# Routing of tokens to experts by index lists built on TensorE, gathers in the expert stage, and a joined combination

## What was changed

The queues in DRAM are gone. The gate stage stores each normalized row once, to `z_d`, in token order. For each token choice it computes its place in the expert's list as a column (`cf`) and a lane (`q`), makes one-hot rows of both in bf16 (the column of up to 288 by VectorE, the lanes times the tile number and times the row number by VectorE for six of a group's eight token columns and by GpSimd for two), and TensorE multiplies them into two PSUM accumulators, which at the end hold, for each of 128 lanes and 288 list columns, the tile and the row of the token listed there. VectorE spreads the one-hots of two groups before between the steps of the current group. Loops are unrolled, the projection reads `x_all` directly and not by way of loads, ScalarE normalizes, and GpSimd adds the kept rows. The arithmetic of `plan` and the conversion of the lists run at the end of the gate stage, in the same block. In the expert stage GpSimd gathers the rows of a tile by its part of the list, five tiles ahead, in six buffers, with list parts held for eight tiles; ident and gain stay loaded from before. The combination is the end of the experts' block: SyncE waits for the last scatters and goes on.

```diff
-REGION = TOKENS + SLOTS
+SUB = SLOTS // P
+SPAN = SUB * ((TOKENS + SLOTS - 1) // SLOTS)
+LIST = EXPERTS * SPAN
+LIST_ALL = LIST + 2 * SUB
...
-def dispatch(nc, d, h, x_all, kept_d, queue_d, keep):
-def plan(nc, d, queue_d, keep, shares, table):
+def dispatch(nc, d, h, x_all, kept_d, z_d, keep):
...
+                for g in range(GROUPS):
+                    b = g % 2
+                    sp.wait_ge(z_done, 4 * g + 4)
+                    rows = z_d[512 * g:512 * g + 512, :].rearrange("(t p) c -> p t c", p=P)
+                    sp.dma_start(rows[:, :, 0:C], z[b][:, :, :]).then_inc(z_sent[b], 16)
+                    sp.dma_start(rows[:, :, C:2 * P], z[b][:, :, P:C]).then_inc(z_sent[b], 16)
+                    if g + 2 < GROUPS:
+                        keep_rows(g + 2)
+                sp.wait_ge(z_sent[0], 32 * (GROUPS // 2 + 1))
+                sp.wait_ge(z_sent[1], 32 * (GROUPS // 2))
...
+                def total(g):
+                    b = g % 2
+                    pool.wait_ge(hk_in[b], 16 * (g // 2 + 1))
+                    pool.wait_ge(xp_done, 4 * g + 4)
+                    pool.tensor_tensor(h[:, 4 * g:4 * g + 4, :], hk[b][:, :, :], xp[b][:, :, :], ALU.add).then_inc(sum_done, 1)
+                def lane_hots(g):
+                    b = g % 2
+                    pool.wait_ge(q_done, g + 1)
+                    pool.wait_ge(prep, 4)
+                    if g > 1:
+                        pool.wait_ge(list_done, g - 1)
+                    for i in range(ON_VECTOR, 8):
+                        at = q[b][:, i // 2, i % 2:i % 2 + 1]
+                        pool.tensor_scalar(tile_lane[b][:, i, :], lanes[:, :], at, entry[:, 4 * g + i // 2, i % 2:i % 2 + 1],
+                                           ALU.is_equal, ALU.mult).then_inc(pool_lane, 1)
+                        pool.tensor_scalar(row_lane[b][:, i, :], lanes[:, :], at, lane,
+                                           ALU.is_equal, ALU.mult).then_inc(pool_lane, 1)
+                for g in range(GROUPS):
+                    total(g)
+                    if g > 0:
+                        lane_hots(g - 1)
+                lane_hots(LAST)
...
+                def put_hots(g, *part):
+                    b = g % 2
+                    dve.wait_ge(place, 4 * g + 4)
+                    dve.wait_ge(q_done, g + 1)
+                    dve.wait_ge(prep, 4)
+                    if g > 1:
+                        dve.wait_ge(list_done, g - 1)
+                    for i in part:
+                        if i < ON_VECTOR:
+                            at = q[b][:, i // 2, i % 2:i % 2 + 1]
+                            dve.tensor_scalar(tile_lane[b][:, i, :], lanes[:, :], at, entry[:, 4 * g + i // 2, i % 2:i % 2 + 1],
+                                              ALU.is_equal, ALU.mult).then_inc(lane_done, 1)
+                            dve.tensor_scalar(row_lane[b][:, i, :], lanes[:, :], at, lane,
+                                              ALU.is_equal, ALU.mult).then_inc(lane_done, 1)
+                        dve.tensor_scalar(by_expert(hot_col[b][:, i, :])[:, :, 0:width(g)], by_expert(columns[:, :])[:, :, 0:width(g)],
+                                          cf[b][:, i // 2, i % 2:i % 2 + 1], None, ALU.is_equal).then_inc(col_done, 1)
...
+                def split_slots(g):
+                    dve.wait_ge(prod_done, 2 * g + 2)
+                    dve.tensor_reduce(sl[:, :, :], prod[:, :, :, :], AX_X, ALU.add).then_inc(sl_done, 1)
+                    dve.wait_ge(sl_done, g + 1)
+                    if g == LAST:
+                        dve.tensor_tensor(si[:, :, :], sl[:, :, :], pad, ALU.add).then_inc(place, 1)
+                    else:
+                        dve.tensor_copy(si[:, :, :], sl[:, :, :]).then_inc(place, 1)
+                    dve.wait_ge(place, 4 * g + 2)
+                    dve.tensor_scalar(ci[:, :, :], si[:, :, :], 7, None, ALU.arith_shift_right).then_inc(place, 1)
+                    dve.wait_ge(place, 4 * g + 3)
+                    if g > 1:
+                        dve.wait_ge(col_done, 8 * (g - 1))
+                    dve.tensor_copy(cf[g % 2][:, :, :], ci[:, :, :]).then_inc(place, 1)
+                    dve.wait_ge(place, 4 * g + 4)
+                    if g > 1:
+                        dve.wait_ge(lane_done, 2 * ON_VECTOR * (g - 1))
+                        dve.wait_ge(pool_lane, 2 * (8 - ON_VECTOR) * (g - 1))
+                    dve.scalar_tensor_tensor(out=q[g % 2][:, :, :], in0=cf[g % 2][:, :, :], scalar=-float(P), in1=sl[:, :, :],
+                                             op0=ALU.mult, op1=ALU.add).then_inc(q_done, 1)
...
+                for g in range(1, GROUPS):
+                    add(g)
+                    if g > 1:
+                        earlier(g - 1)
+                    statistics(g)
+                    if g > 1:
+                        put_hots(g - 2, 0)
+                    moments(g)
+                    if g > 1:
+                        put_hots(g - 2, 1)
+                    variance(g)
+                    if g > 1:
+                        put_hots(g - 2, 2)
+                    inverse(g)
+                    logit(g - 1)
+                    if g > 1:
+                        put_hots(g - 2, 3)
+                    center(g)
+                    choose(g - 1)
+                    if g > 1:
+                        put_hots(g - 2, 4)
+                    mark(g - 1)
+                    if g > 1:
+                        put_hots(g - 2, 5, 6, 7)
+                    slots(g - 1)
+                    split_slots(g - 1)
+                earlier(LAST)
+                logit(LAST)
+                put_hots(LAST - 1, 0, 1, 2, 3)
+                choose(LAST)
+                put_hots(LAST - 1, 4)
+                mark(LAST)
+                dve.tensor_tensor(diff[:, :], v8[:, :, 1], v8[:, :, 0], ALU.subtract).then_inc(diff_done, 1)
+                put_hots(LAST - 1, 5, 6, 7)
+                slots(LAST)
+                split_slots(LAST)
+                earlier(GROUPS)
+                put_hots(LAST, *LAST_ORDER)
...
+                dve.wait_ge(rank_done, GROUPS + 1)
+                at = say(dve.tensor_copy(counts[:, :], lg_rk[:, 128:128 + EXPERTS]))
...
+                dve.wait_ge(list_done, GROUPS)
+                hole = say(dve.scalar_tensor_tensor(out=empty[:, :], in0=tile_list[:, 0:LIST], scalar=0.5,
+                                                    in1=wide[:, P + LIST:P + 2 * LIST], op0=ALU.is_lt, op1=ALU.mult))
...
+                no = say(dve.scalar_tensor_tensor(out=entry_no[:, :], in0=tile_list[:, 0:LIST], scalar=float(P),
+                                                  in1=row_part[:, :], op0=ALU.mult, op1=ALU.add))
...
+                say(dve.scalar_tensor_tensor(out=list_to[:, 0:LIST], in0=entry_no[:, :], scalar=-float(P), in1=empty[:, :],
+                                             op0=ALU.add, op1=ALU.add))
...
+                late_done = say(dve.scalar_tensor_tensor(out=late[:, :], in0=entry_no[:, :], scalar=-float(P), in1=late[:, :],
+                                                         op0=ALU.add, op1=ALU.subtract))
...
+                say(dve.tensor_scalar(list_from[:, 0:LIST], late[:, :], 0.0, None, ALU.max))
...
+                at = say(dve.tensor_tensor(table[:, 1, :], base[:, :], surplus_col, ALU.add))
...
+                def project(g):
+                    for k in range(4):
+                        half = 2 * g + k // 2
+                        if half > 2:
+                            pe.wait_ge(xp_done, 2 * (half - 2))
+                        for s in range(2):
+                            mm = pe.matmul(acc[half % 3][:, 256 * (k % 2):256 * (k % 2) + C],
+                                           x_all[:, s, 512 * g + P * k:512 * g + P * k + P], wp[:, s, :],
+                                           start=(s == 0), stop=(s == 1))
+                        mm.then_inc(acc_done, 1)
...
+                def enlist(g):
+                    b = g % 2
+                    order = ORDER if g < LAST else LAST_ORDER
+                    for n, i in enumerate(order):
+                        pe.wait_ge(col_done, 8 * g + n + 1)
+                        if i < ON_VECTOR:
+                            pe.wait_ge(lane_done, 2 * ON_VECTOR * g + 2 * i + 2)
+                        else:
+                            pe.wait_ge(pool_lane, 2 * (8 - ON_VECTOR) * g + 2 * (i - ON_VECTOR) + 2)
+                        hot = by_expert(hot_col[b][:, i, :])[:, :, 0:width(g)]
+                        final = g == LAST and n == 7
+                        pe.matmul(by_expert(tile_list[:, 0:LIST])[:, :, 0:width(g)], tile_lane[b][:, i, :], hot, start=False, stop=final)
+                        mm = pe.matmul(by_expert(row_list[:, 0:LIST])[:, :, 0:width(g)], row_lane[b][:, i, :], hot, start=False, stop=final)
+                    mm.then_inc(list_done, 1)
...
+                for g in range(GROUPS):
+                    if g + 1 < GROUPS:
```

(180 more changed lines are left out.)

645 lines of the change are left out of this document (289 added, 356 removed).

## What the kernel has to compute

```python
x = x + a                                   # a: attention output after its projection
h2 = _layernorm(x, ln2_g, ln2_b)
t = h2.reshape(-1, d)                       # 4416 tokens, d = 192
logits = t @ gate_w.T + gate_b              # 8 experts
top_val, top_idx = jax.lax.top_k(logits, 2)
score = jax.nn.softmax(top_val, axis=-1)
cw = jnp.zeros((T, E), t.dtype).at[jnp.arange(T)[:, None], top_idx].add(score)
for e in range(E):                          # hidden size 768
    he = jax.nn.gelu(t @ w1[e].T + b1[e], approximate=False)
    ye = he @ w2[e].T + b2[e]
    out = out + cw[:, e:e + 1] * ye
return x + out.reshape(b, n, d)             # and the outer residual, from kept_d
```

## Where the time went without the edit

| | |
|---|---|
| median of 3 runs | 1309.54 us (1302.02 to 1311.72) |
| profiled execution: own time / span | 1315.54 / 1313.8 us |
| PE busy, whole span | 1052.9 us (80%) |
| DVE / ACT / POOL busy | 780.2 / 649.4 / 448.5 us |
| mean granted TensorE clock | 0.87 |

### One profiled run, no edit

How to read it: one execution, slowest core, us unless ns; L and a number is a source line. 1 busy time by engine, 2 the same in 40 slices (tenths; PEclk the granted TensorE clock), 3 DMA queues, 4 the chain that set the end, 5 groups by cost and what they waited for, 6 DMA issues and landing times. The chain is left out here.

```text
span 1313.8 us, 30310 instructions
## 1 busy us (share of the span) xinstructions
PE 1052.9 (80%) x10339; PEld 940.7 (72%) x10339; DVE 780.2 (59%) x2523; ACT 649.4 (49%) x1338; POOL 448.5 (34%) x581
## 2 busy tenths in 40 slices
PE   5846899999997669999999588620899999999960
PEld 5735777887876557788787477510899999999950
DVE  5456488868865866777777466712444444444427
ACT  0132477757753726777776221210656565555520
POOL 5716566746710032222221046640122222222220
PEclk8967899969986879999999766755899999999985
DMA  9934777756631265665665244415788888888819
GB/s 255 174 80 113 158 160 168 164 128 139 146 68 45 74 162 136 148 146 134 144 149 107 55 132 126 123 48 128 218 244 238 239 241 249 223 231 247 246 58 310
DMA packets 144145, 208.62 MB, mean 159 GB/s; under 512 B 39610, under 2 KB 107322, under 8 KB 143868
## 3 DMA queue, kind: packets, MB, share of 16 engines
q1 hardware_dynamic: 131356, 186.63, 55.6%
q0 software_dynamic: 9024, 18.53, 5.3%
q10 hardware_dynamic: 3616, 1.55, 0.6%
HBM read 144.22 MB, written 55.34 MB: 152 GB/s over the span
## 5 line engine op out<-in xcount | busy, mean ns | idle before, releaser
L708 DVE TENSOR_REDUCE qkv_w_mt_ps<-qkv_w_s_ps 69x6 f32<-69x414 f32 x256 | 150.9, 590 | 120.2 <-PE qkv_w_s_ps L820 120.1
L1570 POOL DMA_INDIRECT y_scratch<-moe_y,moe_place x84 | 80.8, 962 | 270.1 <-DVE moe_y L1637 257.9
L820 PE MATMUL qkv_w_s_ps<-qkv_w_ks,qkv_w_qs 96*69 96x140 f32 x1536 | 163.6, 244 | 8.7 <-DMA qkv_w_ks<-parts_scratch 7.2
L1683 PE MATMUL moe_down<-moe_w,moe_ht 128*128 128x192 f32 x1008 | 170.6, 326 | 0.0
L607 ACT ACTIVATE qkv_w_qs<-qkv_w_mt_ps,qkv_w_parity 24x414 fp32r<-24x414 f32 x256 | 140.1, 594 | 58.5 <-PE qkv_w_mt_ps L844 52.4
L1683 PEld LDWEIGHTS moe_down<-moe_w,moe_ht 128*128 128x128 f32 x1008 | 162.8, 190 | 0.0
L1602 ACT ACTIVATE moe_ht<-moe_up,moe_b 128x256 f32<-128x256 f32 x252 | 105.4, 473 | 113.5 <-PE moe_up L1674 111.2
L820 PEld LDWEIGHTS qkv_w_s_ps<-qkv_w_ks,qkv_w_qs 96*69 96x69 f32 x1536 | 124.9, 146 | 36.4 <-issue 6.7
L624 ACT ACTIVATE qkv_w_pt<-qkv_w_st_ps 69x414 f32<-69x414 f32 x256 | 128.1, 513 | 13.0 <-PE qkv_w_st_ps L853 9.9
L1617 DVE TENSOR_TENSOR moe_lo<-moe_raw,moe_hi 128x768 fp32r<-128x768 f32 x42 | 40.2, 958 | 156.3 <-ACT moe_hi L1584 156.3
L853 PE MATMUL qkv_w_st_ps<-qkv_w_qs,qkv_w_ks 128*69 128x140 f32 x768 | 103.8, 246 | 22.2 <-ACT qkv_w_qs L607 22.2
(11 more groups left out here) (235 smaller groups left out, 2560.7 us busy)
## 6 DMA issues: line engine op xcount, KB each, us to landing
moe_w<-w2T_dram SPq DMA_DIRECT2D x42, 576.0 KB, 4.2
qkv_w_qs<-parts_scratch SPq DMA_DIRECT2D x192, 105.0 KB, 4.5
qkv_w_ks<-parts_scratch SPq DMA_DIRECT2D x96, 210.0 KB, 5.0
moe_raw<-w1T_dram SPq DMA_DIRECT2D x42, 384.0 KB, 3.9
moe_raw<-w1T_dram SPq DMA_DIRECT2D x84, 192.0 KB, 4.4
parts_scratch<-qkv_w_high SPq DMA_DIRECT2D x32, 420.0 KB, 2.5
parts_scratch<-qkv_w_low SPq DMA_DIRECT2D x32, 420.0 KB, 3.0
moe_xr<-queue_scratch SPq DMA_DIRECT2D x42, 193.0 KB, 2.6
```

The source lines that it names most:

```text
L708: dve.tensor_reduce(nm[b2][:, 6 * half:6 * half + 6], s_ps[half][0:SEQ, 0:6 * PITCH].rearrange("p (h t) -> p h t", t=PITCH)[:, :, 0:SEQ], ...
L820: mm = pe.matmul(s_ps[half][0:SEQ, PITCH * j:PITCH * j + 2 * PITCH], qs[k][0:PARTS, x, p, PITCH * b:PITCH * b + SEQ], ks_all[k][0:PARTS, a ...
L1570: pool.indirect_dma_start(y_d, bass.IndirectOffsetOnAxis(place[t % 3][:, j:j + 1], 0), y[k][:, j, :], None).then_inc(stored[k], 16)
L1683: mm = pe.matmul(down[j % 2][:, 0:C], ht[k][:, s, P * j:P * j + P], w2[t % 3][:, s, :], start=(s == 0), stop=(s == 5))
```

## Forecast, written ahead of the run

Two stretches with idle TensorE were taken to set the change's worth, with expert tiles bound by TensorE. Gains of 5 (gate stage), 24 (seam) and 5 us (combination) sum to 34 us, so 1275 us, between 1257 and 1295 us.

## Measured

The edit saved 2.6% of the run time.

The changed kernel takes 1274.68 us (median of 4 runs, 1267.27 to 1278.22) against 1307.79 us (1302.02 to 1311.72). The ratio is 0.9739, 95% interval [0.9691, 0.9787]: faster, by 33 us, with 28 to 40 us in the interval.

A forecast was written before the change was run, and what follows sets the result against it.

The forecast's parts named there:

- terms for gate stage, seam and combination: Gains of 5 us at the gate stage's start, 24 between gate and experts, 5 before the combination; sum 34 us.
- took 26 us off and gave 2 back: Seam from gate to experts: 56 us becomes 30, so 26 less; draining one more group's one-hots takes back 2.
- 5, 3, 10 and 12 us for these: Seam from gate to experts: last one-hots 5 us, block closing 3, chained VectorE operations 10, experts' start about 12.
- the term of 5 us: Seam before the combination: its first load comes 4 us after the last scatter, not 9.4, so 5 us less.
- let the start gain 5 us: Gate stage's start: the projection no longer waits 11.1 us for its loads, counted as 5 us gained.
- the groups stay near 12 us: Gate stage: scatters of 10.4 us a group go, but VectorE and TensorE are nearly as full; some 12 us stay.
- a plain relief of VectorE: Gate stage: VectorE loses the normalization and the sum, and gets one-hots estimated at 3.5 us a group.
- stayed bound by TensorE, as forecast: Expert stage: TensorE bounds the tiles (339 of 380 us); GpSimd's scatters, gathers and copies stay under 8.4 us a tile.
- The way to a slower end that the forecast named: Expert stage: gathers, copies and register loads behind waiting scatters bring GpSimd over 9.4 us a tile, costing 42 us: 1317 us.

## Review

### Why the prediction was right, and where its steps missed

The forecast was 1275 us (1257 to 1295), the measured median 1274.68 us. The total is right and the main cause is the one named, but the agreement to within 1 us is partly luck: the forecast's terms for gate stage, seam and combination were 5, 24 and 5 us, and the pair of traces shows 3, 29 and 8, a sum of 40, while the medians differ by 33.

**The main cause: the seam between the gate stage and the experts.** It gave 28.7 of the some 40 us that the stages of the two traces gained. From the last written slots to the first expert product the kernel before took 56.3 us and the changed one 27.6 us; a second trace of either structure gave 55.3 and 27.7. The forecast took 26 us off and gave 2 back. Four things make up the 28.7 us. The last group's eight scatters, 10.7 us from the last slots to the end of their issue, became 5.0 us of one-hots. Closing the block fell from 8.4 to 1.3 us. The block for constants, table arithmetic and queue ends, 20.6 us, became 7.8 us of arithmetic in the gate stage's own block; the arithmetic was 8.2 us of the 20.6, so this largest part of the gain is the queue ends (9.4 us, landing and closing included) and the wait for constants, and not the arithmetic. No run takes this part back alone; it is read from the two timelines. The experts' start fell from 16.6 to 13.5 us. The forecast had 5, 3, 10 and 12 us for these. So the closing and the arithmetic were put too high (3 and 10 us, measured 1.3 and 7.8), and the start too low (12 us, measured 13.5): without the gain loads it waits for its first gathered rows, which were there 10 us after the block began.

**The idle gap behind each block that ended in scatters was mostly a drain of GpSimd.** The forecast counted 4 us from the last scatter to the combination's first load, taking the landing to be larger than it is; 1.4 us were measured, so the term of 5 us was 8 us. The profile shows GpSimd's own DRAIN, its sequencer's instruction at the end of a block, of 6.91 us between the scatters and the old combination, and of 5.94 us between the gate's scatters and the old block for the table. Joining the combination alone to the kernel before gave a ratio of 0.9955 [0.9914, 0.9997], and the 9.4 us became 1.4 us. With eight scatters put back at the end of the changed gate stage, the next block began 3.3 us later, and the DRAIN took 0.71 us. With a single one at the stage's start, the DRAIN took 3.70 us and not 3.62, all but 0.1 us of it beside one-hots. So a fixed price of some 6 us for using software DMA is excluded, and scatters at a block's end are paid twice: with their own issue and landing, and with a DRAIN that grew with their number in four blocks but isn't set by the number alone (6.27 and 5.13 us after the same 168).

**The gate stage: the sum nearly right, its terms not.** The forecast let the start gain 5 us and the groups stay near 12 us. The loads of the projection did go, but by it the start gained 1 us at most, and then lost more: counted from the stage's first load, ScalarE's second square root (one a group) came after 21.1 us, and 22.0 before, and the third after 38.1 us, and 33.6 before. With the sum of the kept rows back on VectorE the third came after 35.8 us, so 2.3 us of this loss belong to that part of the change. The rest may be the deeper software pipeline, which takes longer to fill; no run shows it alone. The groups then ran at 11.7 us, against 12.5 us (the six intervals up to the ninth root). The whole, to the last slots, gained 3.0 us.

**VectorE bounds the new groups, and one part of the change costs time.** In the 40 us from 780 on, VectorE was busy 38.38 us, against 27.20 us before, at a granted clock of 0.76. GpSimd's sum over 128x768 lies over one VectorE one-hot in each of seven groups, which then takes five to six times as long:

```profile
837.65 1.80 POOL L1224 TENSOR_TENSOR all_h<-disp_hk,disp_xp 128x768 f32<-128x768 f32 x1
...
838.00 1.50 DVE L1300 TENSOR_SCALAR disp_tile_lane<-disp_lanes,disp_q,disp_small 128x128 bf16<-128x128 bf16 x1
839.42 0.30 DVE L1302 TENSOR_SCALAR disp_row_lane<-disp_lanes,disp_q,disp_small 128x128 bf16<-128x128 bf16 x1
```

The Trainium skill's page "SBUF — State Buffer", section "Who interferes with whom", says that a VectorE instruction in a two-port mode and a GpSimd instruction exclude each other from their common port pair, and that the later one waits for the whole of the earlier. The trace agrees for the sum: the one-hot that starts at 838.00 ends at 839.50, with the sum that began at 837.65 and is shown until 839.45. In one group the one-hot is shown from 0.09 us before its sum, and still ends with it, 1.94 us later, which fits the lock and not the order. For GpSimd's own one-hots no run shows such a block: between 857.07 and 860.56 they lie over 14 of VectorE's, which take 0.28 to 0.39 us as elsewhere, while GpSimd's take 0.82 to 0.94 us and not 0.79:

```profile
858.83 0.93 POOL L1234 TENSOR_SCALAR disp_tile_lane<-disp_lanes,disp_q,disp_small 128x128 bf16<-128x128 bf16 x1
858.85 0.28 DVE L1300 TENSOR_SCALAR disp_tile_lane<-disp_lanes,disp_q,disp_small 128x128 bf16<-128x128 bf16 x1
```

With the sum back on VectorE the long one-hots were gone and the stage took 119.4 us to the last slots, not 124.5 (123.6 and 124.8 us in two more kernels with the sum on GpSimd). The forecast had counted the moved sum as a plain relief of VectorE; it cost about 5 us instead.

**The expert stage stayed bound by TensorE, as forecast, but only thanks to the depth of the gathers.** It took 344.5 us, against 347.2 us, and traces of nearly equal code lie 3 to 4 us apart. GpSimd had room: it waited 126.0 us in all for results, about 3 us a tile. The way to a slower end that the forecast named, GpSimd too busy for a tile's time, did not come about. A related one is real: with three buffers for the gathered rows and not six, so gathers two tiles ahead and not five, the kernel took 1626.06 us (one run), and TensorE waited 6.8 us a tile for its rows. A gather then stands in GpSimd's list behind the scatter of results that come late in a tile, and TensorE waits for that same gather, whose rows are there 6.6 us after its issue.

**What a single pair of profiles would have told wrongly.** The two spans differ by 48.8 us, the medians by 33.1 us. Of this surplus of 15.7 us, 6.8 us lie in unchanged code, and the rest can't be assigned to a stage with certainty. The stage sums of the change (3 + 28.7 + 8, and 3 in the expert stage that may be chance) make 40 to 42 us, at or just above the upper end of the interval of 28 to 40 us.

### What to carry to other kernels

An idle stretch between two stages deserves as careful a look as a busy engine: here 37 of the 40 us gained in the stages came from two seams, and the instructions at the block's own line told what filled them. Where GpSimd scatters stand at the end of a block and the next stage can wait for their landing itself, join the two, so that the drain runs beside other work. Work moved from VectorE to GpSimd isn't always free: look on the timeline whether VectorE's short operations grow long beside it, as they did beside the sum and not beside the one-hots. Gathers in a list that also holds late scatters were free here five tiles ahead and cost 8.3 us a tile at two.

### What the runs showed of the hardware

- GpSimd's DRAIN at the end of a block lasted 5.94 us after 72 software scatters and 6.91 us after 84, with all transfers landed; 0.71 us after 8. After 32 gathers it lasted 2.7 us beyond GpSimd's last operation. With 84 gathers and 84 scatters it was 6.27 us, and 5.13 us in the kernel with three row buffers, so the number alone doesn't set it.
- From the end of the last scatter's issue to the first load behind it 1.4 us passed, landing included. The rows of a gather issued among the expert stage's weight loads were there 6.6 us (median) after its issue in the kernel with three buffers, and those of the plain loads of the kernel before after 2.6 us (193 KB) and 3.2 us (64 KB).
- A VectorE one-hot of 0.30 us took 1.50 to 1.94 us beside a GpSimd sum of 1.8 us, and 0.28 to 0.39 us beside GpSimd's one-hots of 0.82 to 0.94 us.
